# Layer 0's values product with the values as weights, 32 columns for each of four head groups

## The edit

The values become the weights and the turned probabilities move. `V0` gets four copies of each row tile, one for each place `i` of a head in its group of four; copy `i` holds only the 8 columns of head `i` of every group, and zeros elsewhere (cleared once by GpSimd; ScalarE's value store becomes four activations, one for each `i`). A matmul takes 32 columns of a copy (one group `c`), moves one head's `P0T` (128 queries) past them, and writes partitions `32 c` to `32 c + 31`; over `i` and the two row tiles the results accumulate in one PSUM region, which after 32 matmuls a tile holds the output already turned. A step's two heads are now of two neighbouring groups, and the products of two steps (8 matmuls) are issued together behind the turn of every even step. `P0T` has four buffers. Since the output is turned, the reciprocals are spread to 128 columns, turned in the output's place and stored by ScalarE, and one VectorE multiplication a tile replaces two. Space for the larger `V0` comes from buffers shared with later stages; the other path keeps its own values in `VG`.

```diff
-        V0 = eb("V0", [P, B * KT0, P])
+        V0 = eb("V0", [P, B * KT0, GH, P])
...
+        def heads0(hp):
+
+            i, s = hp // 2, hp % 2
+            return [(GH * c + i, c) for c in (2 * s, 2 * s + 1)]
...
             pool.memset(identb[:, :], 0.0).then_inc(s_const0, 1)
+            pool.memset(V0[:, :, :, :], 0.0).then_inc(s_vz, 1)
...
-                        pool.wait_ge(s_s0, 8 * (t - 2) + 2 * g + 2)
+                        pool.wait_ge(s_s0, 8 * (t - 2) + 7 + g // 2)
...
-                if t >= 2 or hp % 2 == 0:
-                    pe.wait_ge(s_qm, GROUPS * t + hp // 2 + 1)
+                if hp < 2:
+                    pe.wait_ge(s_qm, GROUPS * t + 2 * hp + 2)
...
-            def out0(t, hp):
-
-                pe.wait_ge(s_pts, 8 * t + hp + 1)
-                half, b = hp // 4, t // QT
-                if hp % 4 == 0 and t + half:
-                    pe.wait_ge(s_on0, 2 * t + half)
-                if t == NT // 2 and hp == 0:
+            def out0(t, i):
+
+                b, bank = t // QT, 4 + t % 2
+                pe.wait_ge(s_pts, 8 * t + 2 * i + 2)
+                if i == 0 and t >= 2:
+                    pe.wait_ge(s_on0, t - 1)
+                if t == NT // 2 and i == 0:
                     pe.wait_ge(s_proe, len(JOBS))
-                for r in range(2):
-                    h = 2 * (hp % 4) + r
-                    for kt in range(KT0):
-                        last = pe.matmul(PS[:, 4 + h // 4, (h % 4) * P:(h % 4 + 1) * P],
-                                         P0T[:, hp % 2, r, kt, :], V0[:, b * KT0 + kt, :],
-                                         start=(kt == 0), stop=(kt == KT0 - 1))
+                for kt in range(KT0):
+                    for c in range(GROUPS):
+                        rows = slice(GW * c, GW * (c + 1))
+                        last = pe.matmul(PS[rows, bank, 0:P], V0[:, b * KT0 + kt, i, rows],
+                                         P0T[:, (2 * i + c // 2) % 4, c % 2, kt, :],
+                                         start=(i == kt == 0), stop=(i == GH - 1 and kt == KT0 - 1))
                 last.then_inc(s_o0, 1)
 
-            def turn_out0(t):
-                pe.wait_ge(s_on0, 2 * t + 2)
+            def turn_recip(t):
+                pe.wait_ge(s_spr, t + 1)
...
-                pe.transpose(PS[:, 7, 0:P], O0[:, :, :].rearrange("p h e -> p (h e)"), ident[:, :])\
-                    .then_inc(s_ot, 1)
+                pe.transpose(PS[:, 7, 0:P], spread[:, :], ident[:, :]).then_inc(s_rt, 1)
...
-                    if hp:
-                        turn0(t, hp)
-                        out0(t, hp - 1)
-                    else:
-                        if t:
-                            out0(t - 1, 7)
-                        turn0(t, hp)
+                    turn0(t, hp)
+                    if hp % 2 == 0 and t + hp:
+                        out0(t + (hp - 2) // 8, (hp - 2) % 8 // 2)
                     if t and hp == 1:
-                        turn_out0(t - 1)
-                    if t and hp == 2:
+                        turn_recip(t - 1)
+                    if t and hp == 3:
                         project0(t - 1)
-            out0(NT - 1, 7)
-            turn_out0(NT - 1)
+            turn_recip(NT - 1)
+            out0(NT - 1, GH - 1)
             project0(NT - 1)
...
+                if what == "v":
+                    a.wait_ge(s_vz, 1)
+                    turned = PS[:, job_bank(n), :].rearrange("p (t c i e) -> p i t c e", c=GROUPS, i=GH, e=HD0)
+                    own = V0[:, 4 * half:4 * half + 4, :, :]\
+                        .rearrange("p t j (c i e) -> p j i t c e", c=GROUPS, i=GH)
+                    for i in range(GH):
+                        last = a.activation(own[:, i, i, :, :, :], turned[:, i, :, :, :], ACT.Copy)
+                    last.then_inc(s_proe, 1)
+                else:
+                    a.activation(dst, PS[:, job_bank(n), :], ACT.Copy).then_inc(s_proe, 1)
...
-                if n >= 2:
-                    a.wait_ge(s_o0, n - 1)
-                a.activation(P0T[:, hp % 2, :, :, :].rearrange("p r k n -> p (r k n)"),
+                if n >= 4:
+                    a.wait_ge(s_o0, n // 2 - 1)
+                a.activation(P0T[:, hp % 4, :, :, :].rearrange("p r k n -> p (r k n)"),
                              PS[:, 2 + hp % 2, :], ACT.Copy).then_inc(s_pts, 1)
...
+            def store_recip(t):
+                a.wait_ge(s_rt, t + 1)
+                if t:
+                    a.wait_ge(s_on0, t)
+                a.activation(recT[:, :], PS[:, 7, 0:P], ACT.Copy).then_inc(s_rts, 1)
...
-            def norm0(t, half):
-                v.wait_ge(s_p0, 8 * t + 4 * half + 4)
-                v.reciprocal(rec0[:, 8 * half:8 * half + 8], sum0[:, t % 2, 8 * half:8 * half + 8])\
-                    .then_inc(s_rec, 1)
-                v.wait_ge(s_rec, 2 * t + half + 1)
-                v.wait_ge(s_o0, 8 * t + 4 * half + 4)
...
+            def spread_recip(t):
+                v.wait_ge(s_p0, 8 * t + 8)
+                v.reciprocal(rec0[:, :], sum0[:, t % 2, :]).then_inc(s_rec, 1)
+                v.wait_ge(s_rec, t + 1)
+                if t:
+                    v.wait_ge(s_rt, t)
+                v.tensor_copy(spread[:, :].rearrange("p (c i e) -> p c i e", c=GROUPS, i=GH),
+                              rec0[:, :].rearrange("p (i c o) -> p c i o", c=GROUPS, o=1)
+                              .to_broadcast([P, GROUPS, GH, HD0])).then_inc(s_spr, 1)
+
+            def norm0(t):
+                v.wait_ge(s_rts, t + 1)
+                v.wait_ge(s_o0, GH * (t + 1))
+                v.tensor_tensor(O0T[:, :], PS[:, 4 + t % 2, 0:P], recT[:, :], ALU.mult).then_inc(s_on0, 1)
...
                     max0(t, hp)
-                    if t and hp == 1:
-                        norm0(t - 1, 1)
+                    if t and hp == 0:
+                        spread_recip(t - 1)
                     if hp in (1, 3) and t + 1 < NT:
                         pack_counts(t + 1, hp // 2, 6)
...
                     if t and hp == 3:
+                        norm0(t - 1)
+                    if t and hp == 5:
                         add0(t - 1)
-                    if hp == 5:
-                        norm0(t, 0)
```

More of the change, by code:

```diff
@@ L103, in program @@
         B2 = sb("B2", [P, P])
+        with ExitStack() as shared:
+            VG = shared.enter_context(nc.sbuf_tensor("VG", [P, KT0, P], F32))
+            packed = shared.enter_context(nc.sbuf_tensor("packed", [P, LOWS, HIGHS], F32))
+            count = shared.enter_context(nc.sbuf_tensor("count", [P, KEYS0], F32))
+            spread = shared.enter_context(nc.sbuf_tensor("spread", [P, P], F32))
+            recT = shared.enter_context(nc.sbuf_tensor("recT", [P, P], F32))
         yb = sb("yb", [P, 2, 4, P])
         wi = sb("wi", [P, 2 * F1 + FC1 * P], I32)
+        with ExitStack() as shared:
+            P0T = shared.enter_context(nc.sbuf_tensor("P0T", [P, 4, 2, KT0, P], F32))
         wf = sb("wf", [P, 2 * F1 + FC1 * P])
@@ L127, in program @@
         picks_i = eb("picks_i", [P, NT * P // 2], I32)
-        picks_f = eb("picks_f", [P, 2, NT * P // 2])
         high = eb("high", [P, NT * P // 2], BF16)
         low = eb("low", [P, NT * P // 2], BF16)
-        packed = eb("packed", [P, LOWS, HIGHS])
-        count = eb("count", [P, KEYS0])
         count1 = eb("count1", [P, KEYS0])
@@ L137, in program @@
         T0 = eb("T0", [P, 2, 2, KEYS0])
+        picks_f = T0[:, :, :, :].rearrange("p a b k -> p (a b k)").rearrange("p (u n) -> p u n", u=2)
         P0 = eb("P0", [P, 2, 2, KEYS0])
-        P0T = eb("P0T", [P, 2, 2, KT0, P])
         mx0 = eb("mx0", [P, H0])
@@ L159, in program @@
         gacc = eb("gacc", [P, H0, HD0])
-        gown = eb("gown", [P, H0, HD0])
+        gown = spread[:, :].rearrange("p (h e) -> p h e", e=HD0)
         ff = eb("ff", [P, 3, 5, 512])
@@ L238, in program @@
         s_qm = sem("masked_q_ready")
-        s_s0, s_t0, s_nb, s_p0, s_pt, s_pts, s_o0, s_rec, s_on0, s_ot, s_ots, s_y0 = (
+        s_s0, s_t0, s_nb, s_p0, s_pt, s_pts, s_o0, s_rec, s_spr, s_rt, s_rts, s_on0, s_y0 = (
             sem(n) for n in ("l0_scores", "l0_max", "l0_negmax", "l0_probs", "l0_probsT",
-                             "l0_probsT_stored", "l0_out", "l0_recip", "l0_normed", "l0_outT",
-                             "l0_outT_stored", "l0_proj"))
+                             "l0_probsT_stored", "l0_out", "l0_recip", "l0_recip_spread",
+                             "l0_recip_turned", "l0_recip_stored", "l0_normed", "l0_proj"))
+        s_vz = sem("values_cleared")
         s_range, s_rrow, s_flag = sem("pick_range"), sem("pick_range_row"), sem("flag_ready")
@@ L692, in scores0 @@
                     pe.wait_ge(s_t0, n - 1)
-                for r in range(2):
+                for r, (h, c) in enumerate(heads0(hp)):
                     last = pe.matmul(PS[:, hp % 2, r * KEYS0:(r + 1) * KEYS0],
-                                     QM[:, u, 2 * hp + r, :],
```

(58 more changed lines are left out.)

## What the kernel has to compute

```python
q = (x_q @ W_q.T).reshape(b, nq, H, HD)
c_kv = x_kv @ W_kv_down.T
c_sel = c_kv[jnp.arange(b)[:, None, None], indices]
kv = (c_sel @ W_kv_up.T).reshape(b, nq, K, 2, H, HD)
k = kv[:, :, :, 0]
v = kv[:, :, :, 1]
scores = jnp.einsum('bqhd,bqkhd->bqkh', q, k) * SCALE
attn = jax.nn.softmax(scores, axis=2)
out = jnp.einsum('bqkh,bqkhd->bqhd', attn, v).reshape(b, nq, d)
return out @ W_out.T
```

## The kernel as it stood

| | us |
|---|---|
| median of 3 runs | 1107.36 (1106.75 to 1110.92) |
| profiled execution, its own time | 1106.54 |
| span of the profile | 1104.6 |
| TensorE busy (matmuls) | 1012.2 (92%) |
| VectorE busy | 768.3 (70%) |
| ScalarE busy | 724.4 (66%) |
| GpSimd busy | 376.3 (34%) |
| values product of layer 0 (L723), matmul busy | 73.2 (512 records) |

### Its profile

How to read it: one execution, slowest core, us unless ns; L and a number is a source line. 1 busy time by engine, 2 the same in 40 slices (tenths; PEclk the granted TensorE clock), 3 DMA queues, 4 the chain that set the end, 5 groups by cost and what they waited for, 6 DMA issues and landing times.

```text
span 1104.6 us, 19239 instructions
## 1 busy us (share of the span) xinstructions
PE 1012.2 (92%) x6613; PEld 830.8 (75%) x6613; DVE 768.3 (70%) x1727; ACT 724.4 (66%) x1548; POOL 376.3 (34%) x508
## 2 busy tenths in 40 slices
PE   5699898365799999999999999999999999999977
PEld 2588787234588888888888888888888888888764
DVE  4876665395367777777777677777777777777775
ACT  3476667453477777776777767777777767777642
POOL 6951110135323234353233445323344532323000
PEclk9699999767599999999999999999999999999998
DMA  4000000201222112122211213121121212111100
GB/s 134 1 2 2 1 1 2 108 31 30 49 50 71 41 40 56 46 80 49 71 41 41 55 41 86 42 73 45 41 51 45 84 43 50 41 40 44 27 1 20
DMA packets 32900, 49.04 MB, mean 44 GB/s; under 512 B 5920, under 2 KB 26656, under 8 KB 32800
## 3 DMA queue, kind: packets, MB, share of 16 engines
q1 hardware_dynamic: 32800, 47.77, 16.6%
HBM read 12.49 MB, written 0.52 MB: 12 GB/s over the span
## 4 chain that ended last, share of the span: by engine, by line
PE 71%; DVE 2%; ACT 1%; issue 1%; DMA 0%; POOL 0%; SPq 0%; DVEq 0%; ACTq 0%
PE PS L965 18%; PE PS L948 12%; PE PS L977 9%; PE PS L985 9%; PE PS L978 8%; PE PS L950 3%; PE PS L994 2%; PE PS L904 2%; PE PS L906 2%; PE PS L905 2%; PE PS L927 1%; DVE negpart L1661 1%; PE PS L1058 1%; PE PS L1060 1%; ACT PU L1232 1%
## 5 line engine op out<-in xcount | busy, mean ns | idle before, releaser
L1673 DVE TENSOR_TENSOR PL<-PS,PH 123x512 fp32r<-123x512 f32 (+1 forms) x416 | 284.0, 690 | 190.0 <-ACT PH L1242 187.2
L1242 ACT ACTIVATE PH<-PS 123x512 fp32r<-123x512 f32 (+1 forms) x416 | 245.9, 600 | 213.9 <-PE PS L965 213.9
L965 PEld LDWEIGHTS PS<-ident,PU 128*123 128x123 f32 (+1 forms) x1664 | 237.0, 185 | 54.9 <-issue 23.8
L965 PE MATMUL PS<-ident,PU 128*123 128x128 f32 (+1 forms) x1664 | 261.1, 279 | 3.3 <-ACT PU L1232 2.3
L1661 DVE TENSOR_REDUCE negpart<-PS 128x1 f32<-128x804 f32 x256 | 242.1, 986 | 18.5 <-PE PS L950 17.1
L1232 ACT ACTIVATE PU<-PS,negmax 128x804 f32<-128x804 f32 (+1 forms) x256 | 235.0, 927 | 15.9 <-DVE negmax L1664 15.9
L985 PE MATMUL PS<-PL,CNH 123*128 123x512 f32 (+1 forms) x416 | 192.1, 462 | 0.1
L948 PE MATMUL PS<-KN,QN 64*128 64x402 f32 x768 | 179.5, 368 | 5.1 <-DMA QX<-QN 3.0
L950 PE MATMUL PS<-KX,QX 64*128 64x402 f32 x768 | 178.9, 366 | 0.0
L948 PEld LDWEIGHTS PS<-KN,QN 64*128 64x128 f32 x768 | 135.4, 190 | 48.9 <-issue 37.3
L977 PE MATMUL PS<-PH,CNH 123*128 123x512 f32 (+1 forms) x416 | 169.8, 408 | 0.3 <-ACT OS L1248 0.3
(11 more groups left out here) (173 smaller groups left out, 1292.0 us busy)
## 6 DMA issues: line engine op xcount, KB each, us to landing
KX<-KN SPq DMA_DIRECT2D x128, 201.0 KB, 3.0
QX<-QN SPq DMA_DIRECT2D x64, 128.0 KB, 2.3
RAW<-in_ctxN SPq DMA_DIRECT2D x4, 832.0 KB, 4.6
RAW<-in_ctxT SPq DMA_DIRECT2D x4, 804.0 KB, 4.5
AT<-in_keys SPq DMA_DIRECT2D x2, 256.0 KB, 4.0
X<-in_x SPq DMA_DIRECT2D x1, 512.0 KB, 5.8
W<-in_w SPq DMA_DIRECT2D x2, 256.0 KB, 3.9
wkraw<-in_wk SPq DMA_DIRECT2D x1, 512.0 KB, 5.4
```

The source lines that it names most:

```text
L965: last = pe.transpose(PS[0:m, 4 + n % 2, u * P:(u + 1) * P], PU[:, i % 2, u, kt * TK:kt * TK + m], ident[:, :])
L1242: a.activation(PH[0:m, n % 2, :], PS[0:m, 4 + n % 2, :], ACT.Copy).then_inc(s_ph, 1)
L1673: v.tensor_tensor(PL[0:m, n % 2, :], PS[0:m, 4 + n % 2, :], PH[0:m, n % 2, :].bitcast(F32), ALU.subtract).then_inc(s_pl, 1)
```

## On the chip

The edit saved 1.2% of the run time.

With the change the kernel takes 1094.01 us (median of 4 runs, 1092.89 to 1095.14) beside 1107.05 us before: a ratio of 0.9877, 95% interval 0.9855 to 0.9900, or 13 us. The profiled execution took 1092.89 us, its span is 1091.1 us, 13.5 us shorter than that of before. All of it lies in layer 0. From the start of its first scores to that of its last projection it takes 151.2 us (34.1 to 185.3 us) where it took 165.4 (33.5 to 198.9); the turns of probabilities in the second attention begin 13.7 us earlier (285.8 against 299.5 us) and end 13.5 us earlier.

What follows compares the result with a forecast made beforehand. The prediction took TensorE to bound the layer 0 loop; from 1107.05 us before, 14 us saved in pairs with a burst, less 4 us taken back, gave 1097 us, 8 in 10 between 1083 and 1114.

Steps and rivals of the forecast that it cites:

- TensorE bounds the loop: Layer 0 loop: TensorE is busy 19.29 of 20 us at full clock, against 13.80 on VectorE and 14.57 on ScalarE.
- The sum of a pair: Layer 0 pair without a burst: turn to product 0.49, product 0.90, scores to turn 2.68, together 4.07 us.
- The prediction's other side: Layer 0 products: quarters run one after the other, 4.97 us a pair, 1118 us in all; slower was given 0.19.
- A product's two fp32 records share a quarter: Layer 0 products: a product's last record overlaps the next one's first, so 0.90 us a pair where 1.80 stood.
- A plain pair stays at 4.07 us: Layer 0 pair without count matmuls: still needs 0.49 + 0.90 + 2.68 = 4.07 us after the change.
- A pair with a count burst gains about 0.9 us: Layer 0, twice a tile: no second product in TensorE's way, about 0.9 us saved each, 14 us in all.
- the forecast 1.8: Layer 0 tile at full clock: the saving of about 0.9 us a pair with a burst, twice a tile.
- 4 us come back: Layer 0: 4 us taken off the gain, as VectorE's count copies meet earlier scores and values' stores become four each.

## Afterwards

### Why the prediction came out, and which step missed

The main cause of the 13 us: with 32 columns of the values as weights, the 16 product records of a pair of steps take 0.57 us from the first of them to the next scores, four beginning within 20 ns. With weights of 128 columns in the same order they took 1.79 us, and the kernel 1121.7 us; with 32 it takes 1094.0. The narrow weights are worth 27.7 us, about 14 of which pay for gathering the product of two steps in one place. Whether the records overlap because neighbours use different quarters of the array, as the change was meant to work, no run here shows: none put all products on one quarter.

- *TensorE bounds the loop, and a pair of steps is its turn, its product and a latency behind the scores.* The sum of a pair held. That TensorE bounds it held at the tile's boundary; in plain pairs (those without a count burst) it had waited 0.4 to 0.7 us for the exponentials before the change already. The prediction's other side, quarters that run one after the other, was to take 1.80 us a pair and 4.97 us from turn to turn, 1.4 us more a tile, 1118 us in all; with weights of 128 columns it measured 1.79, 4.96, 1.5 and 1121.7.
- *A product's two fp32 records share a quarter, so only neighbouring products overlap, by half: 0.90 us a pair.* This is the step that missed. That the records of one quarter wait for one another was the author's estimate, and no run shows it. The 16 records (8 matmuls in the program, two records each) took 0.57 us, four beginning within 20 ns and the next four some 0.11 us later. With four of one quarter in a row, by the program's order, the product took 0.59 us, where that reading gave 1.4. Against 1.79 us with full width 0.57 is a factor of 3.1, and it holds idle time: in each pair the weight loading stands still for 0.17 us ahead of the narrow weights and 0.20 us behind them, which it does not around wide ones.
- *A plain pair stays at 4.07 us, its product being all that changes.* It measured 3.99: of the 0.33 us that the shorter product gives, the way from the turn to the product took 0.10 and that from scores to turn 0.15. The 0.10 comes with the narrow weights, since with 128 columns that way stayed at 0.49 us. The other plain pair of the tile gained 0.37 us (4.23 to 3.86). That is why so large a miss in the overlap moved the sum so little: behind the product the latency of maximum and exponentials takes over, and TensorE waits 1.1 to 1.3 us for them before the turn that ends a plain pair.
- *A pair with a count burst gains about 0.9 us, twice a tile.* It gained at one place and not at the other. The stretch across the tile's boundary went from 6.36 to 4.38 us, as three products in TensorE's way became one; gathering alone, with weights of 128 columns, brought it to 5.11. The other burst's pair gained 0.13, for it had held one product only. Together with the rest a tile at full clock gained 2.56 us against the forecast 1.8.
- *4 us come back through VectorE's count copies and the values' stores.* More than that is missing, and no run shows that it is lost there. At full clock a gain of 2.56 us on each of 8 tiles would make 20 us; layer 0 got 14.2. Part went to the clock: TensorE, thinner than before, was granted 0.83, 0.91 and 0.91 of full speed between 120 and 180 us, where before it was 0.91 for 120 to 140 and 1.00 after; two steps that met a fall of the granted clock to 0.50 took 5.17 us instead of 3.89. With matmuls that nothing reads in TensorE's waits, those at the tile's boundary among them, the clock stayed full there in the run that was traced, and that kernel took 1091.1 us (0.9864 of before, 0.9843 to 0.9884, an interval that overlaps the change's). The rest lies between 40 and 100 us, where layer 0's later projections share the steps, and was not taken apart; the clock falls there too (0.61 from 45 to 50 us and 0.56 from 65 to 70, where before it was 0.96 and 1.00). GpSimd's clearing of the values' space delayed nothing that the trace shows: it took 3.52 us out of the 9.54 us that GpSimd had waited, and the next work began at 11.42 us against 11.49.

So 1097 us against 1094.0 owes something to luck. It rests on two errors of opposite sign: an overlap taken at little more than half its size, and a latency and a clock that gave most of the difference back.

### What to carry to other kernels

A matmul that uses 8 of 128 output columns can turn its operands round and do with weights of 32 columns; measure what a burst of such matmuls takes as one (here 0.57 us for 16 records), and not what a record takes (0.29 us on the mean). Before adding up what a faster engine saves, follow the chain that is left: here 16 records in 0.57 us instead of 1.80 were worth 0.08 us in one plain pair, and 2 us where three products and a burst had stood in a row. And an engine that has been thinned out should be looked at again for its clock: here it was granted 0.83 and 0.91 from 120 to 160 us where it had been 0.91 and 1.00.

### What the runs showed of the hardware that was not expected

- Four records in a row for one quarter of the columns, by the program's order, cost nothing that shows: 0.59 us for 16 records, against 0.57 with the quarters in turn. The trace does not tell which of them overlap.
- Going from weights of 128 columns to weights of 32 and back took time of its own: 0.17 us without a weight load ahead of the narrow ones and 0.20 us behind, beside 0.38 us for the 16 loads. With weights of 128 columns throughout, neither was there.
- Work without a result went with another granted clock, but only in some places: 8 records in each of steps 4 and 6 left it as it was (0.83, 0.91, 0.91 in the three stretches from 120 to 180 us). With 6 more behind each count burst, where TensorE had passed 16 matmuls of 32 moving columns and then waited 0.7 us, and 16 in the last tile, it was 1.00 in the traced run; whether the kernel gets faster by it the times leave open. With products of full width, TensorE was granted 1.00 in every stretch from 60 to 200 us, although it waited 1.30 us before turns there too.
